# Row maxima by add-and-max without the mask product, and five smaller edits, in a transformer kernel

## What was changed

Six edits. The row maxima come from one VectorE instruction per query tile that adds a mask from SBUF and takes the maximum; the mask product in `s` is dropped, and `s` and its maxima go head by head, one bank each. v is written straight into one of two buffers in place of a copy by ScalarE. The ranks of the experts come from differences of logits. eps is added on GpSimd. The attention output is turned by halves of its columns (half the heads, both tiles) in place of by tiles. For batch 0 q and k of the second tile have a buffer of their own (in `x2`, whose load comes later). The estimated lengths and shifts of the scheduler are set anew, and its DMAs are modelled with a common queue. Cut to its core:

```diff
-            for e in range(2):
-                bank, h = ps_s[:, e * D:(e + 1) * D], 2 * p + e
-                pe.matmul(bank[:, 0:3 * P].rearrange("p (b k) -> p b k", b=3)[:, 0:3:2, :], cbf[:, 0:P],
-                          cbf[:, P:2 * P].rearrange("p (r k) -> p r k", r=1).broadcast_to([P, 2, P]),
-                          start=True, stop=False, skip_group_check=True)
-                pe.matmul(bank[:, 0:P], qt[0:PEAK, h, 0:P], kt[0:PEAK, h, 0:P], start=False, stop=False, ...)
-                ins = pe.matmul(bank[:, P:3 * P], qt[0:PEAK, h, P:2 * P], kt[0:PEAK, h, :], start=False, stop=True, ...)
-            ins.then_inc(S["s_done"], 1)
+        def s_step(g, h):
+            k, e = H * g + h, h % 2
+            if k > 1:
+                pe.wait_ge(S["s_max"], k - 1)
...
+            bank = ps_s[:, e * D:(e + 1) * D]
+            pe.matmul(bank[:, 0:P], qt[0:PEAK, h, 0:P], kt[0:PEAK, h, 0:P], start=True, stop=True)
+            pe.matmul(bank[:, P:3 * P], qt[0:PEAK, h, P:2 * P], kt[0:PEAK, h, :], start=True, stop=True)\
+              .then_inc(S["s_done"], 1)
...
-            nc.vector.tensor_reduce(pm[:, p, :, :],
-                                    ps_s[:, :].rearrange("p (e f) -> p e f", e=2)[:, :, 0:3 * P]
-                                    .rearrange("p e (b k) -> p e b k", b=3), AX_X,
-                                    ALU.max, negate=True).then_inc(S["s_max"], 1)
-        def peak_min(g, n):
...
+        def s_max(g, h):
+            dve.wait_ge(S["s_done"], H * g + h + 1)
...
+            bank = ps_s[:, h % 2 * D:(h % 2 + 1) * D]
+            for t in range(NT):
+                keys = P * (t + 1)
+                part = slice(P * t, P * t + keys)
+                ins = nc.vector.tensor_tensor_reduce(masked[:, h % 2, part], bank[:, part],
+                                                     cbf[:, 3 * P - keys:3 * P], 1.0, -3.0e38, ALU.add, ALU.max,
+                                                     pm[:, h // 2, h % 2, t:t + 1])
+            ins.then_inc(S["s_max"], 1)
...
-                    dst = vn[:, t, :]
+                    dst, src = v[:, g % 2, t, :, 0:HD], src.rearrange("p (h d) -> p h d", d=HD)
+                    if g > 1:
+                        dve.wait_ge(S["pv_done"], NP // 2 * (g - 1))
...
-        def v_copy(g):
...
+        def normed(g, t, u):
+            return x2[:, u, :] if g == 0 and t else qf[:, u, :]
...
+                else:                                             # x2_load of batch 0
+                    sp.wait_ge(S["turned"], 2 * NT)
...
+        def scales(var, ve, rs, nm, mean, done, shift, n):
+            nc.gpsimd.tensor_scalar(ve, var, LN_EPS, None, ALU.add).then_inc(done, 1)
+            pool.wait_ge(done, 2 * n - 1)
+            power(rs, ve, 1).then_inc(done, 1)
+            pool.wait_ge(done, 2 * n)
+            negated(nm, mean, rs).then_inc(shift, 1)
...
-            nc.vector.tensor_scalar(ve, mv[:, 1:2], LN_EPS, None, ALU.add).then_inc(steps, 1)
...
+        def at(g, n):
+            pe.wait_ge(S["o_norm"], NP // 2 * g + NP // 4 * (n + 1))
...
+            for t in range(NT):
+                for c in range(2):
+                    chunk = 2 * n + c
+                    ins = pe.transpose(ps_tr[:, (2 * t + c) * P:(2 * t + c + 1) * P],
+                                       on[:, t, chunk * P:(chunk + 1) * P], ident)
...
         def wo(g, t, c):
+            if c % 2 == 0:
+                pe.wait_ge(S["atl_ready"], v_tile(g, c // 2))
...
         def route_rank(g):
+            dve.wait_ge(S["h_out"], NT * (g + 1))
...
+            nc.vector.tensor_tensor(ahead[:, :, :, :], lj, li, ALU.subtract).then_inc(st, 1)
+            dve.wait_ge(st, k + 1)
+            nc.vector.tensor_tensor(ahead[:, :, :, :], ahead[:, :, :, :], limit, ALU.is_gt).then_inc(st, 1)
+            dve.wait_ge(st, k + 2)
+            nc.vector.tensor_reduce(rank[:, :, :], ahead[:, :, :, :], AX_X, ALU.add).then_inc(st, 1)
...
-            for t in range(NT):                                   # route_rank before: after the softmax
-                pj, pi = ...                                      # probabilities of expert j, i
-                nc.vector.tensor_tensor(gt[:, t * E:(t + 1) * E, :], pj, pi, ALU.is_gt)
-                ins = nc.vector.tensor_tensor(ge[:, t * E:(t + 1) * E, :], pj, pi, ALU.is_ge)
...
```

More of the change, by code:

```diff
@@ L59 @@
 LOAD = dict(PE=1.5, DVE=1.5)
[L60 to L75, removed]
@@ new lines @@
+TRANSFER = dict(w_load=(0.8, 2.4), x_load=(1.5, 2.4), x2_load=(1.5, 2.4), y_store=(0.8, 1.8), expand=(2.6, 0.6),
+                expand_k=(2.6, 0.6))
+SHIFT = dict(at=(-171.6, -0.79), at_high=(-60.1, 1.29), at_low=(-8.3, 0), exp=(-145.4, -1.05), expand=(170, -1.28),
+             expand_k=(-189.2, -0.91), ffn=(13.2, -0.15), ffn_out=(173.5, 0), h=(16.5, 0.57), h_out=(-72.3, -2.06),
+             hwt=(-102.1, -0.22), hwt_high=(54.8, -0.64), hwt_low=(338.5, 0.32), land_expand=(-4.4, 0),
+             land_expand_k=(16.9, 0), land_w_load=(12.3, 0), land_x2_load=(-3.2, 0), land_x_load=(-6.6, -0.18),
+             land_y_store=(6.6, -0.17), lift=(-99.4, 1.42), ln1_norm=(332.5, -0.25), ln1_power=(190.3, -0.95),
+             ln1_stats=(387.1, 0), ln2_norm=(-72.1, -0.56), ln2_power=(23.3, 0), ln2_stats=(-161.4, 0.58),
+             mask=(-66.1, -1.45), o_copy=(-80.7, -0.34), o_norm=(1.1, 0.46), o_turn=(-48, -0.27),
+             peak_copy=(610.6, -0.56), peak_pieces=(-63.6, -0.09), peak_rows=(21.5, 1.09),
+             peak_turn=(-167.3, -0.78), piece_high=(-215.9, -0.11), piece_low=(-88.9, 0.35),
+             piece_mid=(203, -0.61), piece_rest=(-194.6, 0.06), pv=(12.3, 0), qk_norm=(369.2, 0),
+             qk_power=(-2.2, 0.15), qkv=(11.2, -0.9), qkv_out=(-13.7, 0), route_exp=(-368.2, 2.25),
+             route_max=(-23, -2.08), route_rank=(-449.7, 0), route_weight=(-481.1, 1.61), s=(-2.7, 0.43),
+             s_max=(-327.1, -0.45), small_constants=(-185, 0), st=(-16.3, 0.83), turn=(-95.9, 0.73),
+             w_high=(-320.9, 0), w_load=(68.8, -0.07), w_low=(50.4, -2.4), w_low_pool=(58.7, -0.9),
+             wo=(-34.2, 1.48), wo_out=(49.1, 0.7), x2_bias=(-30.7, 0), x2_load=(45.2, 0.32), x2_plus=(-84.9, 0.14),
+             x2t=(-47.9, -0.71), x2t_high=(248.5, -1.65), x2t_low=(-232.6, -0.79), x_load=(45.7, 0.81),
+             xt=(-79, 0.43), xt_high=(-49.3, -0.18), xt_low=(-52.6, -1.81), y_store=(-94.2, 0.64))
@@ L110, in work @@
             after.append(("wo", NB - 1, 1, KC - 1))
-        add("w_high", (n,), "ACT", 0.62, after)
+        add("w_high", (n,), "ACT", 0.56, after)
         add("w_low" if on_vector(n) else "w_low_pool", (n,), "DVE" if on_vector(n) else "POOL",
@@ L122, in work @@
         for t in range(NT):
-            add("ln1_stats", (g, t), "DVE", 1.1, [("x_load", g)])
-            add("ln1_power", (g, t), "POOL", 0.95, [("ln1_stats", g, t)])
-            add("ln1_norm", (g, t), "ACT", 0.6, [("ln1_power", g, t)])
+            add("ln1_stats", (g, t), "DVE", 0.9, [("x_load", g)])
+            add("ln1_power", (g, t), "POOL", 1.2, [("ln1_stats", g, t)])
+            add("ln1_norm", (g, t), "ACT", 0.76, [("ln1_power", g, t)])
             add("xt", (g, t), "PE", 0.46, [("ln1_norm", g, t), ("qkv", b, t, 2, KC - 1)], take="turns")
@@ L134, in work @@
                 if n == 2:
-                    first.append(("v_copy", b))
+                    pass
+                elif a and (g or not t):
+                    first.append(("turn", *last, n))
                 elif a:
-                    first.append(("turn", *last, n))
+                    pass
                 else:
@@ L153, in work @@
                     continue
-                add("qkv_out", (g, t, n), "DVE", 1.8 if n < 2 else 0.69, [("qkv", g, t, n, KC - 1)], give="products")
+                add("qkv_out", (g, t, n), "DVE", 1.6 if n < 2 else 0.72, [("qkv", g, t, n, KC - 1)] +
+                    ([("pv", g - 2, NP // 2 - 1)] if n == 2 else []), give="products")
                 if n < 2:
-                    add("qk_power", (g, t, n), "POOL", 1.3, [("qkv_out", g, t, n)])
-                    add("qk_norm", (g, t, n), "ACT", 0.6, [("qk_power", g, t, n)])
+                    add("qk_power", (g, t, n), "POOL", 1.2, [("qkv_out", g, t, n)])
+                    add("qk_norm", (g, t, n), "ACT", 0.76, [("qk_power", g, t, n)])
             for u in range(2):
@@ L162, in work @@
                     last = ("piece_low", g, 0, u) if t else ("piece_low", b, 1, u)
-                    add("lift", (g, t, u), "ACT", 0.95, [("turn", g, t, u), last] + ([] if g or t else [("small_constants", 0)]), give="turns")
+                    add("lift", (g, t, u), "ACT", 1.48, [("turn", g, t, u), last] + ([] if g or t else [("small_constants", 0)]), give="turns")
                     add("piece_high", (g, t, u), "ACT", 0.55,
                         [("lift", g, t, u)] + [spread(b, n, r) for n in range(HALVES) for r in range(2)])
-                    add("piece_rest", (g, t, u), "DVE", 0.6, [("piece_high", g, t, u)])
```

(124 more changed lines are left out.)

131 lines of the change are left out of this document (43 added, 88 removed).

## The computation

```python
def attn_a(x):                       # B, S, D = 4, 256, 512
    q, k, v = split(clip(x @ Wqkv.T, -8, 8), 3)
    q, k = layer_norm(q) * q_w + q_b, layer_norm(k) * k_w + k_b
    scores = q @ k.T / 4 + slopes * (pos_k - pos_q)           # per head, ALiBi
    scores = where(pos_k <= pos_q, scores, -1e30)             # causal
    return (softmax(scores) @ v) @ Wout.T
def attn_b(x):                       # the same rows as 32 blocks of 64 tokens
    q, k, v = x @ Wq.T + bq, x @ Wk.T + bk, x @ Wv.T + bv
    return softmax(causal(q @ k.T / 4)) @ v @ Wo.T + bo
def ffn(x):
    logits = x @ W_gate.T                                     # 8 experts
    top_p, top_i = top_k(softmax(logits), 2)
    route_w = scatter(top_p / sum(top_p), top_i)              # zero elsewhere
    h = einsum('bnd,erd->bner', x, A) * route_w[..., None]    # rank 16
    return x @ W_base.T + b_base + einsum('bner,eor->bno', h, B)
x = x + attn_a(norm(x)); x = x + ffn(norm(x))
x = x + attn_b(norm(x)); x = x + ffn(norm(x))
```

## Baseline

| what | before |
|---|---|
| median of 3 runs | 556.47 us |
| profiled execution: its time, its span | 554.51 us, 552.8 us |
| TensorE (PE) busy, instructions | 501.8 us, 91%, 4040 |
| VectorE (DVE) busy, instructions | 357.9 us, 65%, 809 |
| ScalarE (ACT) busy | 273.5 us, 49% |
| GpSimd (POOL) busy | 258.2 us, 47% |
| chain that ended last | PE 72%, DMA 7%, ACT 6%, DVE 4% |
| PE busy from 0 to 60 us, from 500 us to the end | 34.5 us of 60, 39.7 us of 52.8 |

### Profiler output for the unedited kernel

How to read it: one execution, slowest core, us unless ns; L and a number is a source line. 1 busy time by engine, 2 the same in 40 slices (tenths; PEclk the granted TensorE clock), 3 DMA queues, 4 the chain that set the end, 5 groups by cost and what they waited for, 6 DMA issues and landing times.

```text
span 552.8 us, 11131 instructions
## 1 busy us (share of the span) xinstructions
PE 501.8 (91%) x4040; PEld 373.1 (67%) x4040; DVE 357.9 (65%) x809; ACT 273.5 (49%) x498; POOL 258.2 (47%) x465
## 2 busy tenths in 40 slices
PE   2894499989999999999999999999998999999676
PEld 1342277657677777688777877788767987776454
DVE  3564267767766889867757894678365766684234
ACT  5464277546742767645443555345533553345220
POOL 3575377436542466336441465356434653353320
PEclk9998599999999999999999999999999999999778
DMA  8819910540034224460415113510442042300101
GB/s 282 172 47 251 218 59 12 145 115 3 15 103 133 99 80 131 129 200 4 114 53 151 39 51 89 173 39 4 135 128 45 3 117 82 113 1 23 58 0 38
DMA packets 42845, 50.48 MB, mean 91 GB/s; under 512 B 6140, under 2 KB 31484, under 8 KB 42748
## 3 DMA queue, kind: packets, MB, share of 16 engines
q1 hardware_dynamic: 39432, 47.82, 30.2%
q10 hardware_dynamic: 3360, 1.97, 1.6%
HBM read 20.02 MB, written 4.19 MB: 44 GB/s over the span
## 4 chain that ended last, share of the span: by engine, by line
PE 72%; DMA 7%; ACT 6%; DVE 4%; SPq 4%; issue 3%; POOL 2%; ACTq 1%; POOLq 0%; DVEq 0%
PE ps_mm L620 13%; PE ps_mm L621 11%; PE ps_mm L622 11%; PE ps_pv L734 7%; PE ps_s L685 5%; PE ps_tr L627 5%; PE ps_st L709 5%; PE ps_s L690 5%; DMA kt<-pieces_t 4%; SPq L589 3%; DMA xa<-x 3%; PE ps_mm L771 2%; PE ps_s L688 2%; PE ps_st L711 2%; PE ps_pv L627 2%
## 5 line engine op out<-in xcount | busy, mean ns | idle before, releaser
L1133 DVE TENSOR_REDUCE pm<-ps_s 128x6 f32<-128x768 f32 x128 | 122.3, 955 | 68.5 <-PE ps_s L690 67.8
L923 ACT ACTIVATE pt<-ps_st 128x768 f32<-128x768 f32 x128 | 103.8, 811 | 88.7 <-PE ps_st L711 51.8
L1037 POOL TENSOR_SCALAR_AFFINE_SELECT pt<-pt 128x512 f32<-128x512 f32 x128 | 83.1, 649 | 122.6 <-ACT pt L923 122.3
L685 PE MATMUL ps_s<-cbf 128*128 128x256 bf16 x256 | 72.0, 281 | 21.2 <-DMA kt<-pieces_t 14.5
L690 PE MATMUL ps_s<-kt,qt 109*128 109x256 bf16 x256 | 70.6, 276 | 0.0
L709 PE MATMUL ps_st<-qt,kt 112*128 112x256 bf16 x256 | 56.8, 275 | 1.9 <-DMA qt<-nmt 0.9
L688 PE MATMUL ps_s<-kt,qt 109*128 109x128 bf16 x256 | 57.3, 224 | 0.0
L734 PE MATMUL ps_pv<-pt,v 128*17 128x256 f32 (+1 forms) x1024 | 54.1, 329 | 1.9 <-POOL pt L1037 1.1
L685 PEld LDWEIGHTS ps_s<-cbf 128*128 128x128 bf16 x256 | 24.9, 97 | 41.4 <-issue 29.3
L711 PE MATMUL ps_st<-qt,kt 112*128 112x128 bf16 x256 | 49.0, 218 | 0.0
L620 PE MATMUL ps_mm<-wq_h,xt_h 128*128 128x512 f32 x104 | 47.8, 460 | 0.0
(11 more groups left out here) (133 smaller groups left out, 1212.3 us busy)
## 6 DMA issues: line engine op xcount, KB each, us to landing
qt<-pieces_t SPq DMA_DIRECT2D x96, 128.0 KB
kt<-pieces_t SPq DMA_DIRECT2D x84, 128.0 KB
stage<-wqkv SPq DMA_DIRECT2D x18, 256.0 KB, 4.6
xa<-x SPq DMA_DIRECT2D x4, 512.0 KB, 4.7
x<-x SPq DMA_DIRECT2D x4, 512.0 KB, 5.4
stage<-wout SPq DMA_DIRECT2D x8, 256.0 KB, 3.1
mid<-x SPq DMA_DIRECT2D x8, 256.0 KB, 2.3
xa<-mid SPq DMA_DIRECT2D x4, 512.0 KB, 3.8
```

What stands on the lines that cost most here:

```text
L685: pe.matmul(bank[:, 0:3 * P].rearrange("p (b k) -> p b k", b=3)[:, 0:3:2, :], cbf[:, 0:P], cbf[:, P:2 * P].rearrange("p (r k) -> p r k", r ...
L923: nc.scalar.activation(pt[:, p % PT_RING, :, :], ps_st[:, :].rearrange("p (e f) -> p e f", e=2)[:, :, 0:SEQ + P], ACT.Exp, scale=HD ** -0. ...
L1037: nc.gpsimd.affine_select(out=w, in_=w, compare_op=ALU.is_ge, fill=0.0, base=0, pattern=[[0, 4], [1, P]], channel_multiplier=-1).then_inc( ...
L1133: nc.vector.tensor_reduce(pm[:, p, :, :], ps_s[:, :].rearrange("p (e f) -> p e f", e=2)[:, :, 0:3 * P] .rearrange("p e (b k) -> p e b k", ...
```

## Forecast, written ahead of the run

The prediction took TensorE to bound the steady stretch, with VectorE able to follow. It summed 26 us (mask product) - 4 (new waits) + 3 (end) + 2 (beginning) = 27 us, from 556 to 529 us, range 516 to 544 us.

## On the chip

Run time went down by 5.4%.

The kernel after takes 524.64 us (median of 4 runs, 522.27 to 526.89) beside 556.67 us of the kernel before on the same chip (550.31 to 556.93): a ratio of 0.946, with a 95% interval of 0.9404 to 0.9517; that is 32 us by the medians and 30 us by the ratio. The profiled execution took 526.57 us with a span of 524.7 us. The first line here is the page's line of busy times after.

A forecast was written before the change was run, and what follows sets the result against it.

The forecast's parts named there:

- That TensorE bounds the middle: Steady stretch, 300 to 350 us: TensorE busy 49.96 of 50 us at full clock, VectorE 37.38 us.
- a head's mask product costs the distance to the next start: Score step on TensorE: each mask product holds about 0.12 us, 31 us for 256 if all lie in bound stretches.
- the product counted as 26 us: Mask product dropped from TensorE: 26 of 31 us gained, as some heads fall in the beginning and end.
- 4 us for new waits on VectorE: Dearer row maxima on VectorE: it follows at some 70% of the span, with some new waits costing 4 us.
- the rest of the change counted as 5 us: Other edits: 3 us gained at the end, 2 us at the beginning from the own tile for batch 0.
- soften: Hand-over of scores and maxima by one head and one bank: softens the new waits, taken as 4 us.
- That VectorE follows although the maxima get dearer: Row maxima on VectorE: 0.55 to 0.70 us per head, 141 to 180 us; VectorE total near 350 to 385 us.
- The 20 us that the other edits were to take off VectorE: Shorter routing and eps on GpSimd: take some 20 us of work off VectorE.
- The ends: Beginning and end of the kernel: 2 us gained at the beginning, 3 us at the end.
- the output turned by halves: End of the kernel: first half of the turned output ready before the last heads, about 1.5 us gained.
- the routing: End of the kernel: routing holds 4.2 us on the chain of waits; about 2 us of it go.
- The rival, an add-and-max at half the rate: Row maxima on VectorE: about 1.1 us per head, VectorE some 490 us, kernel about 560 us; no separate chance given.

## Afterwards

### Why the prediction came out right in total, and which steps did not

The time, 524.64 us, lies inside the forecast of 516 to 544 us, 4 us below the 529 us. Two terms of the sum missed, in opposite directions: the mask product was counted too dear and the rest of the change too cheap. That the two errors cancel to 4 us is luck.

- **The main cause.** Somewhat more than half of the 30 to 32 us is the mask product, which TensorE no longer computes: with it alone put back, the kernel after takes 541.06 in place of 524.64 us. The other 12 to 13 us are the rest of the change. In the profiles TensorE, which bounds the kernel in the middle, is busy 27.6 us less (501.8 to 474.2 us), and its idle time stayed the same (51.0 and 50.5 us). That the idle time did not grow hangs on the finer hand-over and on the order of the queues: with all instructions of after, a hand-over by pairs (the scores of every second head wait for the maxima of all heads before it, and not only for those in its own bank) puts the kernel back to 556.45 us, with 75.3 us idle, and the scheduler's old shifts to 549.51 us, with 65.1 us idle. The order was fitted to the finer hand-over, so these two losses do not say what each is worth by itself.
- **That TensorE bounds the middle, and that a head's mask product costs the distance to the next start, 0.12 us, and not its 281 ns: right.** With the product put back TensorE is busy 22.5 us more in the middle.
- **The step that failed: the product counted as 26 us, less 4 us for new waits on VectorE.** That is 22 us. Put back into the kernel after it costs 16.4 us by the medians and 18 us by the ratios; taken out of the kernel before alone it gives 13 us. The busy time is there, but the waits were taken too small and at the wrong place: of the 22.5 us 6.7 us turned into waits, and the largest part of them is not for VectorE but for the DMA that carries the maxima to TensorE (4.2 us, with the product 1.6 us). In the kernel before without the product 12.1 of 24.6 us turned into waits.
- **The second step that failed: the rest of the change counted as 5 us, 3 us at the end and 2 us at the beginning, and as nothing in the middle.** The kernel after with the mask product put back is still 12 to 13 us faster than before (541.06 beside 554.01 us). By stretches of these two profiled executions 2.9 us are at the beginning, 5.7 us between the first score product and the last `pv`, and 5.6 us at the end. Of the last, some 2 us go with a granted clock of 0.89 in place of 0.76 that no edit is shown to cause. The prediction let the finer hand-over "soften" waits worth 4 us; in the order of after it is what all 32 us hang on.
- **That VectorE follows although the maxima get dearer: right, but only with the finer hand-over.** 0.55 to 0.70 us per head were forecast and 0.56 us measured; in all it is busy 362.3 us where 350 to 385 us were forecast. The 20 us that the other edits were to take off VectorE came: with the old maxima the kernel after has it busy 337.8 us, the kernel before 357.9 us. The score products wait 2.2 us for the maxima (before 6.6); with the hand-over by pairs they wait 34.6 us.
- **The ends: right in sum.** Forecast were 3 us at the end and 2 us at the beginning; measured 3.3 and 3.4 us. The beginning is due to the smaller edits (or the scheduler's new model of the DMAs) and not to the shifts: the first score product starts at 56.42 us, with the old shifts at 56.96 us, and with the new maxima alone at 61.23 us (before 59.79). At the end more came from the output turned by halves (3.7 to 1.2 us between the last normalisation and the output product, where 1.5 us were forecast) and less from the routing: from the end of the gate product to the end it is 14.0 us before and 13.1 us after, 0.9 in place of 2 us. The routing left the chain, but passes of TensorE 0.43 us apart, at the lower clock, took its place.
- **The rival, an add-and-max at half the rate, did not come:** 0.56 us per head, not 1.1.

What stays open: the parts were undone one at a time, in orders that were fitted to the whole change or to none of it. With the new maxima alone in the kernel before it took 573.15 us, with all but the new maxima 560.38 us. What either would take with shifts of its own was not tried, nor what new shifts alone would give the kernel before, nor which of the small edits carries the 5.7 us in the middle.

### What to carry to other kernels

Work that is taken from the bounding engine shortens a kernel only as far as the others have the next operands ready: look, beside the busy time that falls, at the idle time, and expect part of the gain to turn into waits: here 12.1 of 24.6 us in the old order, and still 6.7 of 22.5 us with the hand-over and the order of the queues changed along with it. Where two engines pass buffers to and fro, wait for the buffer that is used and not for the group: one constant in one wait was worth 32 us here, in an order that was fitted to it. And undo the parts of a change one by one before crediting any of them, for their effects need not add.

### What the runs showed of the hardware

An add-and-max over 128 or 256 elements of PSUM has a duration of 0.29 or 0.42 us in the trace, but the next instruction starts after 0.21 or 0.35 us. A difference of 128 elements is 0.14 us, so only about 0.07 us per instruction are fixed, where the prediction took 0.15 us from a reduction and a copy of the kernel before. Each leaves a second record, 512 accumulator reads of 83 ns, that starts together with the next instruction and costs nothing seen. The Trainium skill, page "VectorE: DVE Perf Modes", section "Two Vector instructions with no wait between them", says that such an operation is two instructions, the main one and an accumulator read; the trace agrees, with 512 of each.

In the kernel after, TensorE stood 2.93 us for a DMA and, after 0.8 us of products, 0.57 us for ScalarE. From 235 us on its passes started 0.42 us apart and not 0.23 us, with a granted clock of 0.50 from 235 to 238 us and of 1.00 again from 239 us: the lower of the two levels, 1.2 and not 2.4 GHz. Seven passes at that distance are some 1.4 us more, so if the waits brought the clock down, they cost more than their length. The Trainium skill, page "TensorE: Matmul & The Clock Gate", section "What's actually happening", says that a clock gate lets through a part of the pulses, by how busy the engine has been recently, and that there are two levels, half and full; the trace agrees, with a granted clock of 0.50 and 1.00.

The small DMA in front of that wait took 6.17 us, while the DMA engines were busy 0.67 of the time from 220 to 230 us; that other transfers delayed it is likely but was not tested.
